# Where the first two expert layers stand among the last routing steps, and spare products in TensorE's waits

**Trace summary.** How to read it: one execution, slowest core, us unless ns; L and a number is a source line. 1 busy time by engine, 2 the same in 40 slices (tenths; PEclk the granted TensorE clock), 3 DMA queues, 4 the chain that set the end, 5 groups by cost and what they waited for, 6 DMA issues and landing times.

```text
span 266.5 us, 8358 instructions
## 1 busy us (share of the span) xinstructions
PE 217.5 (82%) x2130; PEld 189.0 (71%) x2131; DVE 230.3 (86%) x979; ACT 171.7 (64%) x521; POOL 174.3 (65%) x172
## 2 busy tenths in 40 slices
PE   7597887888889898954949999999999999999400
PEld 2476676777777787834629999898998998999300
DVE  4889999999999999999389999988787887887782
ACT  3223876787878787854176776786776676777530
POOL 7523146777777777777645787778777777777540
PEclk9959999999999999985668999999999999999965
DMA  7999901111111111114526545446453343329687
GB/s 198 316 362 297 264 25 41 34 42 42 51 41 41 41 41 41 46 50 100 116 52 186 102 97 109 105 93 113 84 109 90 82 108 81 90 74 352 218 244 229
DMA packets 50761, 32.02 MB, mean 120 GB/s; under 512 B 35401, under 2 KB 43986, under 8 KB 50610
## 3 DMA queue, kind: packets, MB, share of 16 engines
q1 hardware_dynamic: 41536, 20.04, 30.6%
q0 software_dynamic: 4544, 9.48, 11.2%
q10 hardware_dynamic: 4658, 2.23, 2.9%
HBM read 13.00 MB, written 14.70 MB: 104 GB/s over the span
## 4 chain that ended last, share of the span: by engine, by line
PE 56%; DVE 26%; issue 6%; DMA 5%; ACT 3%; POOL 1%; SPq 1%; POOLq 1%; ACTq 0%; DVEq 0%
PE bank L677 7%; PE bank L679 7%; PE bank L678 7%; PE bank L702 6%; PE bank L701 6%; PE bank L703 6%; PE bank L528 5%; DVE nmax L803 3%; DVE x_sb L818 3%; ACT hid L1394 2%; DMA x_sb<-x 2%; DVE st L752 2%; PE bank L544 2%; DVE rope_a L788 2%; DVE topi L856 2%
## 5 line engine op out<-in xcount | busy, mean ns | idle before, releaser
L1497 POOL DMA_INDIRECT ybuf<-ys,dest x78 | 85.5, 1097 | 29.5 <-issue 21.6
L1464 POOL DMA_INDIRECT slots<-rows,slot x64 | 65.8, 1029 | 30.4 <-issue 16.9
L1394 ACT ACTIVATE hid<-bank,b1c 128x256 f32<-128x256 f32 x156 | 61.0, 475 | 28.6 <-PE bank L679 25.0
L702 PE MATMUL bank<-whl,hhl 128*128 x312 | 58.2, 221 | 0.0
L703 PE MATMUL bank<-whl,hhl 128*128 x312 | 57.9, 221 | 0.0
L701 PE MATMUL bank<-whl,hhl 128*128 x312 | 57.9, 221 | 0.0
L1205 DVE SCALAR_TENSOR_TENSOR hhl<-hid,hhl 128x1024 f16<-128x1024 f32 x39 | 47.8, 1225 | 1.3
L677 PE MATMUL bank<-xtT,whl 128*128 128x256 f16 x156 | 44.3, 284 | 4.5 <-ACT hid L1394 3.1
L678 PE MATMUL bank<-xtT,whl 128*128 128x256 f16 x156 | 44.3, 284 | 0.0
L679 PE MATMUL bank<-xtT,whl 128*128 128x256 f16 x156 | 44.3, 284 | 0.0
L1203 DVE TENSOR_SCALAR hhl<-hid 128x1024 f16<-128x1024 f32 x39 | 28.2, 723 | 12.8 <-ACT hid L1394 12.7
(11 more groups left out here) (168 smaller groups left out, 492.4 us busy)
## 6 DMA issues: line engine op xcount, KB each, us to landing
wf<-w SPq DMA_DIRECT2D x1, 2048.0 KB, 9.8
wf<-ybuf SPq DMA_DIRECT2D x4, 512.0 KB, 5.8
wf<-ybuf SPq DMA_DIRECT2D x8, 256.0 KB, 3.8
out<-x_sb ACTq DMA_DIRECT2D x8, 256.0 KB, 2.6
ybuf<-ys,dest POOLq DMA_INDIRECT x78, 2.6
pads<-padt SPq DMA_DIRECT2D x1, 1064.0 KB, 9.5
slots<-pads SPq DMA_DIRECT2D x8, 133.0 KB
slots<-rows,slot POOLq DMA_INDIRECT x64, 2.4
```

Of the source, the lines that this page charges most:

```text
L702: nc.tensor.matmul(ps, hh, lo, start=False, stop=False)
L1394: op = nc.scalar.activation(hid[:, c % 2, k, :], ps_h[c % 2][k], ACT.Gelu, bias=b1c[:, bass.ds(e, 1), k], scale=1.0 / (XS * WS))
L1464: nc.gpsimd.indirect_dma_start(slots, bass.IndirectOffsetOnAxis(slot[:, par, a, k:k + 1], 0), rows[:, par, a, :], None).then_inc(scat[par] ...
L1497: nc.gpsimd.indirect_dma_start(ybuf, bass.IndirectOffsetOnAxis(dest[:, c % EU, a:a + 1], 0), ys[:, c % 3, a, :], None).then_inc(st_y[c % E ...
```

**Old kernel.**

| | before |
|---|---|
| time, median of 3 runs (lowest to highest) | 268.45 us (267.18 to 275.52) |
| time of the profiled execution | 268.79 us |
| its span | 266.5 us |
| TensorE products busy | 217.5 us (82%) |
| TensorE weight loads busy | 189.0 us (71%) |
| VectorE busy | 230.3 us (86%) |
| ScalarE busy | 171.7 us (64%) |
| GpSimd busy | 174.3 us (65%) |
| mean granted TensorE clock | 0.927 |

**Reference program.**

```python
x = x + attention(layernorm(x))              # Q, K rotated; softmax; values; Wo
x_flat = layernorm(x).reshape(4096, 128)
logits = x_flat @ Wr                         # 8 experts
w, ind = top_k(logits, 2); w = softmax(w)
for each expert e:
    h = gelu(x_flat @ W1[e] + b1[e])         # 128 -> 512, exact gelu
    y = h @ W2[e] + b2[e]                    # 512 -> 128
    out += combine[:, e, None] * y
x = x + out
```

**Change tried.** TensorE's program alone is changed. Step 17 of attention (batch 14's logits and positions, batch 15's attention) is written out; its positions move behind the first layer of tile 0. The last step (batch 15's logits and positions) is written out too, behind the first layer of tile 1. Of the twelve registers that hold the experts of the first tiles, two are loaded ahead of the first layer, and ten ahead of batch 15's positions. Nine products of 128x128 by 128x512 in bfloat16 stand in step 16 ahead of the positions of batch 13, and six behind the logits of batch 14; they write a PSUM bank that nobody reads.

```diff
+            def spare_products(many):
+
+                pe.wait_ge(b2_rows, 48)
+                for _ in range(many):
+                    mm = nc.tensor.matmul(bank[0][:, :], crow_b[:, 0:P], b2_b[:, 0:4, :], start=True, stop=True)
+                mm.then_inc(warm_mm, 1)
+
             def step(i, c):
...
                 if has(i, c, B):
                     project(i, c, ps_k, 2, k_mm, rope_k_ok)
+                if isinstance(i, int) and c == B:
+                    spare_products(9)
                 if has(i, c - 3, B):
                     positions(i, c - 3)
...
-            attention_steps(pe, step, 0, 3, 1)
+            attention_steps(pe, step, 0, 3, 2)
...
+            transpose_prob(0, B - 1)
+            attend(0, B - 1)
+            transpose_xn2(0, B - 2)
+            logits(0, B - 2)
+            spare_products(6)
             pe.wait_ge(early, EARLY_STEPS)
-            head = experts(pe, "head", 0)
+            head = dict(enumerate(load_registers(pe, head_experts[:, 0:2], E - 1)))
             up(0, 0, head[0])
+            positions(0, B - 2)
             up(0, 1, head[1])
-            step(0, B + 2)
+            transpose_xn2(0, B - 1)
+            logits(0, B - 1)
+            head.update(enumerate(load_registers(pe, head_experts[:, 2:EXPERT_HEAD], E - 1), 2))
+            positions(0, B - 1)
             pe.wait_ge(seen_next_ok, B)
```

**Effect.** The kernel now needs 0.98% less time.

The changed kernel takes 266.53 us (median of 20 runs, 264.15 to 268.55); the kernel before, run beside it, takes 269.71 us (20 runs, 267.18 to 275.52). The ratio is 0.9902, 95% interval 0.9877 to 0.9927: faster by 1.0%, or 2.6 us of 269.71. The first three runs of before, from which the sum started, had a median of 268.45.

What follows compares the result with a forecast made beforehand. The bound was a chain through batch 15's logits to the expert stage, then VectorE's weight splits: at most 4.66 us earlier, with half a microsecond allowed for a late tile, about 4.1; 268.45 - 4.1 = 264.3 us, range 262.9 to 267.0.

Steps and rivals of the forecast that it cites:

- the sum: Whole kernel: 268.45 us before, less a gain of about 4.1 us, gives 264.3 us.
- the first layer starts earlier: Expert tile 0: no wait for batch 14's positions, two registers replace twelve; waits for its tile, second tile's arrival near 126.
- the nine products fit the wait of 2.51 us: Step 16, before batch 13's positions at 118.01: nine products at about 0.21 us each, 1.9 us in all.
- the way to 269.9 us: Clock falls during the nine: 3.9 us, batch 13's positions 1.4 us late, first layers slow; no separate chance given.
- the price of the two layers: First layers of two expert tiles: 2.6 us at the high clock instead of 5.1, ending near 127.3.
- the clock holds through step 17: Attention step 17, where the granted clock was 0.50: expected to stay high.
- The way from the layers to the logits: From the two layers' end near 127.3 to batch 15's logits near 128.3.
- The bound: VectorE before routing: its four weight splits end at 128.62, so routing starts at most 4.66 us earlier.
- VectorE's idle time of 4.66 us: VectorE's wait until 133.28 us for batch 15's logits; the most by which routing could start earlier.
- the half microsecond allowed for a late tile: Allowance for the tile that the first layer waits for, leaving a gain of about 4.1 us.
- Passed on whole: From routing to the end: the packed expert stage was to keep the whole gain of about 4.1 us.

**Why the time fell, and why by less than predicted.**

The main cause is that the first layers of the first two expert tiles start 2 us earlier. The expert stage begins behind the logits of batch 15, the last batch, and these stand in TensorE's program behind the two layers. In the kernel before, the first layer started 12.10 us behind the scores of batch 15, a mark that lies ahead of all that the change moves: it stood behind the positions of batch 14 and then behind 1.24 us in which twelve registers were loaded. With the new order it starts at 10.02 and 10.14 us, in two traces. The rest comes from the clock: the two layers take 3.26 and 4.33 us in place of 5.09, as part of them runs at 2.4 GHz and not at 1.2. VectorE's maximum of the logits, with which the routing starts, comes 18.85 us behind the scores in the kernel before and 14.84 and 16.02 in the changed one. The terms make up this gain: 2.08 + 1.83 + 0.10 (behind the layers) = 4.01 us in the first trace, 1.96 + 0.76 + 0.11 = 2.83 in the second.

The timed runs agree, less sharply. With the new order alone, no spare product, the kernel ran at 0.9894 of the time before (0.9813 to 0.9975), the full change at 0.9902 (0.9877 to 0.9927). The spare products alone, in the old order, gave 0.9941 (0.9903 to 0.9980). So each part does something by itself, but on top of the order the products add nothing that these runs can show; with the order, the nine alone gave 0.9862 (0.9799 to 0.9925) and the six alone 0.9957 (0.9918 to 0.9995). The intervals overlap; the ranking of these variants is not settled.

Point by point, the prediction of 264.3 us (a gain of 4.1 us, range 262.9 to 267.0; measured 266.53, a gain of 2.6 us by the ratio):

- That the first layer starts earlier was right: the forecast puts it near 10.3 us behind the scores (an end near 127.3 less 2.6, counted from 114.43), and it came at 10.02 and 10.14.
- That the nine products fit the wait of 2.51 us ahead of the positions of batch 13 was right: they took 2.11 us at 2.4 GHz, and these positions kept their distance to the scores, 3.58 us. The fall of the clock during the nine, feared as the way to 269.9 us, did not come.
- The step that failed is the price of the two layers: 2.6 us, both at the high clock. That the clock holds through step 17, the attention step ahead of the layers, was right but for its last products. There it fell, ahead of the layers, and it stayed at 0.50 for some 3 us in one trace and 6.5 us in the other; the layers took 3.26 and 4.33 us. This term of the sum was mis-sized by 0.7 and 1.7 us. In the second trace that is the clock: 2.56 us for the first layer, 0.10 between, 1.67 for the second. In the first trace it is the clock only by 0.22 us (1.53 for the first layer against 1.31 for the second, at the high clock); 0.42 us lie between the layers, where the new order itself puts the positions of batch 14 and where TensorE waited 0.22 us for the second tile. A faster step 17 was worth little in itself, since the first layer then waits for its tile: with the nine and without the six, TensorE waited 2.50 us for it.
- The way from the layers to the logits was priced too low as well, at 1.0 us (127.3 to 128.3). The trace of before already had 1.55 us (131.62 to 133.17); the changed kernel took 1.46 and 1.45.
- The bound was not one. VectorE was taken to be the limit because "its four weight splits end at 128.62", a time read from the kernel before as if fixed. But the splits stand behind the slots of batch 14, these behind the positions of batch 14, and the change itself puts those behind the first layer. From the scores, the splits ended at 14.19 us before (126.13 + 2.49 - 114.43), at 14.89 and 16.08 after. In the changed kernel this cost nothing of its own: the logits were done 0.10 us ahead of the maximum in both traces, and 0.11 us ahead of it in the kernel before, where VectorE waited for them. With the order and the six alone the logits were done 0.42 us ahead of it, and the splits cost 0.3 us.
- So VectorE's idle time of 4.66 us ahead of the maximum is gone, but the maximum came only 4.01 and 2.83 us earlier. That the first trace meets the 4.1 us so nearly is in part luck: the half microsecond allowed for a late tile was used up by the layers and the logits.
- "Passed on whole" failed by a little. ScalarE's first gelu starts 2.53 to 2.54 us behind the maximum in all four traces of the two kernels, but from the maximum to the end the changed kernel takes 133.8 and 133.7 us, before 133.2 and 133.1: 0.6 us were given back later, in the expert stage and the gathering. With the order alone and with the order and the nine it was 133.0 and 132.8, so the order does not bring this about by itself; the cause stays open.

Together: 3.4 us gained in the mean of the two traces where 4.1 were forecast, less the 0.6 given back, is 2.8 us, near the 2.6 of the timed runs. The mean spans of the four traces (266.9 and 265.3) differ by only 1.6 us, as the traces of the changed kernel came to the scores of batch 15 1.2 us later. That lateness arises in the first 53 us, where the granted clock was low once more than in the traces of before; over the eight traces of this study the arrival ran from 114.03 to 116.44 us. How much of the 1.2 us belongs to the change and how much to the runs stays open.

**What to carry to other kernels.**

When a wait is taken out by moving work ahead of it, ask what stood behind the work that was overtaken: here the weight splits of another engine came 0.7 and 1.9 us later, and a limit read from the old trace moved with them. Spare products moved the fall of TensorE's clock to a later place, but not past the work that counts: with the nine of them it fell 6.7 to 7.1 us behind the scores in all four traces, and the layers begin at 10 us. A stage made faster ahead of a transfer ends in a longer wait for it (2.50 us here). Look at the clock where the work that counts runs, in more than one trace: two traces of one program differ by 1.18 us in the stretch that the change was meant to shorten. And take every term of a sum from a row, also the short ones.

**What the runs showed of the hardware.**

The granted clock takes another course in the same program from run to run. In two traces of the changed kernel it fell at the same place, the last products of step 17, but came back behind some 3 us in one and behind 6.5 us in the other, with TensorE busy for all of the windows at the low level in both (3.00 of 3.00 us and 6.50 of 6.50 us). The fall itself moved with the work ahead of it: it came 3.5 to 3.9 us behind the scores of batch 15 in the four traces without the nine spare products, at the end of a wait of 2.5 us, and 6.7 to 7.1 us behind them in the four traces with the nine. The Trainium skill, "TensorE: Matmul & The Clock Gate", section "What's actually happening", says that the low clock is the default and activity releases it, and that the point of release varies from run to run with one kernel; the traces agree on the second, with some 3 and 6.5 us.
